# A GRU feeding a FitzHugh-Nagumo RK4 network: the cubic term added by TensorE through an identity matrix, one reduction instead of two operations on each sum, and the GRU's matmul pairs dealt out as 32, 26, 24 and 14

## The chip, the cores and the metric

The kernel runs on the 8 cores of one Trainium2 chip. The batch of 64 is split into 8 rows per core, and no core talks to another. The metric is the device time of the slowest core in microseconds (us). Engines are called PE (TensorE), DVE (VectorE), ACT (ScalarE) and POOL (GpSimd).

## The reference

```python
def cell(h, x):                       # GRU, 64 steps, D = 512
    gi = x @ W_ih + b_ih
    gh = h @ W_hh + b_hh
    i_r, i_z, i_n = jnp.split(gi, 3, axis=-1)
    h_r, h_z, h_n = jnp.split(gh, 3, axis=-1)
    r = jax.nn.sigmoid(i_r + h_r)
    z = jax.nn.sigmoid(i_z + h_z)
    n = jnp.tanh(i_n + r * h_n)
    h_new = (1.0 - z) * n + z * h
...
def _derivative(q, p, drive, coupling, bias):
    i_couple = jnp.tanh(q) @ coupling.T
    dq = q - q ** 3 / 3.0 - p + drive + i_couple + bias
    dp = EPSILON * (q + ALPHA - BETA * p)
...
x = x + gru(cond_2048, x)             # then RK4 over the 64 steps, drive = x[t]
x = x + rk4(cond_2048, cond_2048, x)  # q clipped to +-20 after each step
```

Each of the 64 time steps has one GRU cell and one RK4 step. The RK4 step has four derivatives, one behind the other, and each needs tanh(q) times the 512x512 coupling matrix before the next q can be formed.

## The kernel before

Features lie on the partitions, 512 as 4 groups (KC) of 128, and 8 batch rows are the columns, so a state is 128x32. A *stage* is one derivative: n = 4t + s with s = 0 to 3. For accuracy near float32 every product is split: weights and moving data are each a high and a low f16 part. The moving tile `mov` (and `hmov` for the GRU) is 32 columns wide for each multiplication, mostly zeros around the 8 high and 8 low columns.

On PE, `stage` issues 16 matmuls with the low weights (they need only `th_done`, the high part of tanh, in two halves) and then 16 with the high weights, which for the first output half wait also for `tl_done`, the low part, again in two halves. It counts `cur_sum` after output half 0 and after half 1. Between stages PE runs the next GRU cell: `candidate_sums`, `reset_sums` and `update_sums` are 16 tile pairs (32 matmuls) each, behind stages 3, 0 and 1. Behind stage 2 there is no filling. In 12 of the steps a `late_input_row` (12 matmuls of 256 columns) stands there; it makes the input side of the GRU for the second half of the sequence.

A stage outside PE: DVE adds the low columns of the bank to a prepared `base` (`add_low`, tile `part`), then the high columns (`next_q`, tile `q` or `qraw`), for each half. ACT makes tanh twice for each half: once into `mov` as f16 (high part, `th_done`), once into `t32` (tile `t` in the trace). DVE subtracts the two (`low_tanh`, `tl_done`). In the meantime DVE makes `sq` = q squared, `v` (the cubic polynomial) and `base` = v + linear terms; POOL and ACT make most linear terms `lin`, the p state (`zs`, `zterm`) and parts of the GRU.

Every engine runs its instructions in the order in which they are written. DVE's order is the loop `for t in range(T)` at lines 777 to 849, with 53 operations a step. In the loop, the waits between engines are semaphores; one operation may start while the one before it is still in flight, unless it waits for its result. Most DVE operations are recorded under line 597 (`stt`) and must be told apart by their tiles.

## Time and profile before

| | |
|---|---|
| time, median of 3 runs | 474.88 us (474.36 to 475.83) |
| profiled execution, its own time | 473.93 us |
| its span (slowest core) | 472.1 us (cores 468.6 to 472.1) |
| busy: PE, DVE, ACT, POOL | 87%, 91%, 63%, 47% |
| granted TensorE clock, mean by core | 0.972 to 0.983 |

The span is from the first to the last instruction, and the profiled time is 1.8 us more. The first 40 us load and split weights; the loop of 64 steps runs from about 40 us to 470 us. A timeline row gives start, duration, engine, line, operation, tiles; "x16" merges equal neighbours, and then the duration is that of the whole run. Durations overlap, so the distance from start to start is what an operation costs in a full queue.

### The profile page before, as it was taken

How to read it: one execution, taken by the hardware profiler on the slowest of the kernel's cores; microseconds unless marked ns; L12 is line 12 of the kernel's file. 1: busy time of each engine (PE TensorE's matmuls, PEld its weight loads, DVE VectorE, ACT ScalarE, POOL GpSimd, SP SyncE). 2: the span in 40 equal slices, each digit the busy share in tenths (PEclk: the TensorE clock that was granted, in tenths of full speed). 3: DMA queues.
4: the chain of work that ended last, by engine and by line, in shares of the span. 5: the costliest groups of instructions: out<-in, count | busy, mean ns of one | idle time of the engine just before them, and what ended most of it. 6: DMA issues, size and time to landing. Idle time of an engine off the chain costs nothing.

```text
span 472.1 us, 37247 instructions; the slowest of 8 cores (468.6 to 472.1 us)
## 1 busy us (share of the span) xinstructions
PE 412.0 (87%) x14624; PEld 400.2 (85%) x14624; DVE 429.8 (91%) x3429; ACT 296.7 (63%) x2039; POOL 221.6 (47%) x914
## 2 busy tenths in 40 slices
PE   0776969999999999999889888899888898888894
PEld 0676868999999999999889888889888898888894
DVE  2677986999999999999999999999999999999996
ACT  3675554666666666666666666666666666666663
POOL 0002663554455444544555454555454555455553
PEclk9997798999999999999999999999999999999996
DMA  6970000000000000000000000000000000000000
GB/s 149 327 240 3 6 3 3 1 13 1 1 1 1 13 1 1 1 13 1 3 5 1 13 1 1 1 13 1 1 2 0 13 1 1 1 13 1 1 1 13
DMA packets 5835, 10.21 MB, mean 22 GB/s; under 512 B 896, under 2 KB 1920, under 8 KB 5760
## 3 DMA queue, kind: packets, MB, share of 16 engines
...
q14 instruction: 60, 0.49, 0.4%
q8 instruction: 15, 0.25, 0.2%
HBM read 8.42 MB, written 1.05 MB: 20 GB/s over the span
## 4 chain that ended last, share of the span: by engine, by line
PE 73%; DVE 16%; ACT 4%; issue 3%; DMA 2%; SPq 1%; POOL 1%; POOLq 0%; DVEq 0%
PE cur L275 39%; PE rn_b L249 10%; PE rn_b L251 10%; PE x_b L227 5%; DVE part L597 4%; DVE q L597 3%; PE z_b L251 3%; PE z_b L249 3%; ACT mov L417 3%; PE cur L227 2%; DMA wih_raw<-in_w_ih 2%; DVE mov L677 2%; DVE lin L597 2%; DVE z L597 1%; DVE base L597 1%
## 5 line engine op out<-in xcount | busy, mean ns | idle before, releaser
L275 PE MATMUL cur<-mov,cpl_lo 128*128 128x32 f16 x4096 | 143.6, 177 | 36.1 <-ACT mov L417 33.2
L275 PEld LDWEIGHTS cur<-mov,cpl_lo 128*128 128x128 f16 x4096 | 122.7, 96 | 42.2 <-ACT mov L417 38.7
L275 PE MATMUL cur<-mov,cpl_hi 128*128 128x32 f16 x4096 | 147.1, 177 | 0.9 <-DVE mov L677 0.9
L275 PEld LDWEIGHTS cur<-mov,cpl_hi 128*128 128x128 f16 x4096 | 126.0, 96 | 1.6 <-DVE mov L677 1.3
L249 PE MATMUL rn_b<-hmov,whh_lo 128*128 128x32 f16 x2048 | 118.6, 176 | 0.0
L251 PE MATMUL rn_b<-hmov,whh_hi 128*128 128x32 f16 x2048 | 118.6, 176 | 0.0
L417 ACT ACTIVATE mov<-q 128x16 f16<-128x16 f32 x384 | 80.3, 209 | 50.9 <-DVE q L597 46.2
L249 PEld LDWEIGHTS rn_b<-hmov,whh_lo 128*128 128x128 f16 x2048 | 108.5, 96 | 0.0
L251 PEld LDWEIGHTS rn_b<-hmov,whh_hi 128*128 128x128 f16 x2048 | 108.4, 95 | 0.0
L597 DVE SCALAR_TENSOR_TENSOR part<-cur,base 128x16 f32<-128x16 f32 x512 | 86.4, 174 | 11.8 <-PE cur L275 11.2
L677 DVE TENSOR_TENSOR mov<-t,mov 128x16 f16<-128x16 f32 x512 | 90.8, 177 | 5.9
L501 POOL TENSOR_TENSOR zs<-zs,zterm 128x32 f32<-128x32 f32 x192 | 48.2, 251 | 65.3 <-ACT zterm L375 65.3
L418 ACT ACTIVATE t<-q 128x16 f32<-128x16 f32 x384 | 77.2, 201 | 0.0
L249 PE MATMUL z_b<-hmov,whh_lo 128*128 128x32 f16 x1024 | 59.5, 177 | 0.0
L251 PE MATMUL z_b<-hmov,whh_hi 128*128 128x32 f16 x1024 | 59.5, 177 | 0.0
L417 ACT ACTIVATE mov<-qraw 128x16 f16<-128x16 f32 x128 | 26.8, 209 | 51.4 <-DVE qraw L597 51.4
L597 DVE SCALAR_TENSOR_TENSOR q<-cur,part 128x16 f32<-128x16 f32 x384 | 58.9, 169 | 0.0
L249 PEld LDWEIGHTS z_b<-hmov,whh_lo 128*128 128x128 f16 x1024 | 54.4, 96 | 0.0
L251 PEld LDWEIGHTS z_b<-hmov,whh_hi 128*128 128x128 f16 x1024 | 54.3, 95 | 0.0
L501 POOL TENSOR_TENSOR lin<-lin,lin_term 128x32 f32<-128x32 f32 x192 | 47.9, 249 | 9.7 <-DVE hn L597 0.4
L597 DVE SCALAR_TENSOR_TENSOR v<-sq,q 128x32 f32<-128x32 f32 x256 | 51.4, 201 | 0.0
L691 DVE TENSOR_TENSOR sq<-q 128x32 f32<-128x32 f32 x256 | 51.3, 200 | 0.0
...
## 6 DMA issues: line engine op xcount, KB each, us to landing
...
```

What stands on the lines that cost most here:

```text
L227: last = nc.tensor.matmul(out_cols, wp, xp, start=start and k == e == 0, stop=False, skip_group_check=True)
L249: nc.tensor.matmul(slot[:, WITH_LOW_WEIGHTS], whh[1][:, k, m * P:(m + 1) * P], hmov[:, k, WITH_LOW_WEIGHTS], start=first and i == k == 0, ...
L251: last = nc.tensor.matmul(slot[:, WITH_HIGH_WEIGHTS], whh[0][:, k, m * P:(m + 1) * P], hmov[:, k, WITH_HIGH_WEIGHTS], start=False, stop=Fa ...
L275: return nc.tensor.matmul(slot[:, cols], wp[:, k, m * P:(m + 1) * P], t[:, k, cols], start=start, stop=False, skip_group_check=True)
L417: nc.scalar.activation(mov[n % 2][:, k0:k1, HI], src[:, k0:k1, :], ACT.Tanh).then_inc(th_done, 1)
L418: nc.scalar.activation(t32[:, k0:k1, :], src[:, k0:k1, :], ACT.Tanh).then_inc(t32_done, 1)
L501: return nc.gpsimd.tensor_tensor(flat(o), flat(a), flat(b), op)
L597: return nc.vector.scalar_tensor_tensor(out=o, in0=a, scalar=k, in1=b, op0=op0, op1=op1)
L677: nc.vector.tensor_tensor(mov[n % 2][:, k0:k1, LO], t32[:, k0:k1, :], mov[n % 2][:, k0:k1, HI], ALU.subtract).then_inc(tl_done, 1)
L691: nc.vector.tensor_tensor(flat(sq), flat(q[s]), flat(q[s]), ALU.mult).then_inc(sq_done, 1)
```

## The change

For each stage, three things that DVE did move or merge.

- The linear terms are written into PSUM: DVE (`lay_sum`, `lay_first_sum`) puts them into 8 columns (LAID) beside the 8 high and 8 low columns of each group, before PE's stage starts (`cur_laid`). The gate inputs of the GRU are laid in the same way by ACT (`lay`).
- The cubic polynomial is split into two f16 parts (`cubic_high`, `cubic_low`), and PE adds it with one matmul for each output half, through a 128x128 scaled identity matrix (`add_cubic`). The stage now counts `cur_sum` behind these. The first stands behind 12 of the high matmuls, the second behind 16.
- q is then one TENSOR_REDUCE over the three parts (16 outputs, 48 inputs) instead of two operations. The GRU's three gate sums are likewise one reduction each (32 outputs, 96 inputs) instead of two operations each.

The GRU's 48 tile pairs are dealt out anew: 16 pairs behind stage 3 (all low tiles first), 13 behind stage 0, 12 behind stage 1, 7 behind stage 2. The gates come in the order reset, candidate, update. The high part of h is now made on DVE instead of ACT. `next_z` and a new `state_side` stand between the last q of a step and the next step's `clip_q`. The 12 late input rows come four steps later, at the same place in a step. Scale factors are folded into constants. A step of DVE has 48 operations. With 8 more identity matmuls a step, PE has 232 matmuls of 32 columns instead of 224.

```diff
+            GRU_TILES = [(bank, 0, gate, i, k) for bank, gate in ((r_b, 0), (hn_b, 2), (z_b, 1)) for i, k in TILES]
+            FILL_TO = (16, 29, 41, 48)
...
+            def first_fill():
+                wait(gate_laid, "gate_laid")
+                wait(h_split, "h")
+                for j in range(FILL_TO[0]):
+                    low_tile(*GRU_TILES[j], start=j == 0)
+                wait(h_split, "h")
+                for j in range(FILL_TO[0]):
+                    last = high_tile(*GRU_TILES[j])
+                assert FILL_TO[0] == R_TILES
+                last.then_inc(r_sum, 1)
+            def fill(part):
+                for j in range(FILL_TO[part - 1], FILL_TO[part]):
+                    if j == RN_TILES:
+                        wait(gate_laid, "gate_laid")
+                    low_tile(*GRU_TILES[j], start=j in (R_TILES, RN_TILES))
+                    last = high_tile(*GRU_TILES[j])
+                    if j == RN_TILES - 1:
+                        last.then_inc(hn_sum, 1)
+                    if j == len(GRU_TILES) - 1:
+                        last.then_inc(z_sum, 1)
...
-                for kh, (k0, k1) in enumerate(HALVES):
-                    pe.wait_ge(th_done, 2 * n + kh + 1)
+                def add_cubic(mh):
+                    m0, m1 = HALVES[mh]
+                    o = banks[mh].rearrange("p (k c) -> p k c", c=CUR_SLOT)[:, :, AT_HI:AT_LAID]
+                    nc.tensor.matmul(o, identity[:, :], v_parts[:, m0:m1, :], start=False, stop=False,
+                                     skip_group_check=True).then_inc(cur_sum, 1)
+
+                wait(cur_laid, "cur_laid")
+                for k0, k1 in HALVES:
+                    wait(th_done, "th")
                     for mh, (m0, m1) in enumerate(HALVES):
                         for m in range(m0, m1):
                             for k in range(k0, k1):
                                 product(cpl[1], m, mh, k, WITH_LOW_WEIGHTS, start=m == m0 and k == 0)
 
-                for mh, (m0, m1) in enumerate(HALVES):
-                    for kh, (k0, k1) in enumerate(HALVES):
-                        if mh == 0:
-                            pe.wait_ge(tl_done, 2 * n + kh + 1)
-                        for m in range(m0, m1):
-                            for k in range(k0, k1):
-                                last = product(cpl[0], m, mh, k, WITH_HIGH_WEIGHTS)
-                    last.then_inc(cur_sum, 1)
-
+                (m0, m1), (m2, m3) = HALVES
+                for k0, k1 in HALVES:
+                    wait(tl_done, "tl")
+                    for m in range(m0, m1):
+                        for k in range(k0, k1):
+                            product(cpl[0], m, 0, k, WITH_HIGH_WEIGHTS)
+                for kh, (k0, k1) in enumerate(HALVES):
+                    for m in range(m2, m3):
+                        for k in range(k0, k1):
+                            product(cpl[0], m, 1, k, WITH_HIGH_WEIGHTS)
+                    if kh == 0:
+                        wait(v_split, "v")
+                        add_cubic(0)
+                add_cubic(1)
...
+            def lay(bank, source, done):
+                o = bank[:, 0:KC * SLOT].rearrange("p (k c) -> p k c", c=SLOT)[:, :, LAID]
+                nc.scalar.activation(o, source, ACT.Copy).then_inc(done, 1)
...
+                tanh(n + 3, 0, 0)
+                tanh(n + 3, 0, 1)
+                tanh(n + 3, 1, 0)
                 if more:
                     candidate(t + 1)
+                tanh(n + 3, 1, 1)
+                if more:
                     update_gate(t + 1)
-
-                tanh(4 * t + 3)
+                next_p_term(t, 4, q[3])
                 if t + 2 < T:
-                    high_h(t + 2)
-                next_p_term(t, 4, q[3])
...
+                    lay_update_input(t + 2)
...
+            def gate_parts(bank):
+                return bank[:, 0:KC * SLOT].rearrange("p (k c) -> p k c", c=SLOT)[:, :, AT_HI:SLOT].rearrange(
+                    "p k (part b) -> p k b part", part=3)
+            def reset_sums(g):
+                dve.wait_ge(r_sum, g + 1)
+                nc.vector.tensor_reduce(r1[:, :, :], gate_parts(r_b), mybir.AxisListType.X, ALU.add).then_inc(r1_done, 1)
...
+            def high_h(g):
+                dve.wait_ge(zd_done, g + 1)
+                nc.vector.tensor_tensor(hmov[:, :, HI], zd[:, :, :], n_gate[:, :, :], ALU.add).then_inc(h_split, 1)
...
+            def laid_in(s):
+                return cur_pair[s % 2][:, :].rearrange("p (k c) -> p k c", c=CUR_SLOT)[:, :, LAID]
+            def state_side(t):
                 if t > 0:
                     dve.wait_ge(z_done, t)
...
+                axpy(z_drive, z, H[0][0] * UNIT * Q_UNIT[0], drive_bias).then_inc(z_drive_done, 1)
+            def lay_first_sum(t):
+                dve.wait_ge(z_drive_done, t + 1)
+                dve.wait_ge(x1_done, t + 1)
+                stt(laid_in(0), x1[t % 2][:, :, :], c * UNIT, z_drive[:, :, :]).then_inc(cur_laid, 1)
+            def first_sum(t):
+                axpy(w1, x1[t % 2], c * UNIT, z_drive).then_inc(w1_done, 1)
+            def start_second_sum(t):
+                dve.wait_ge(w1_done, t + 1)
+                axpy(lin[1], z, term(1, 0), w1).then_inc(lin_done[1], 1)
+            def lay_sum(t, s):
+                if s == 1:
+                    dve.wait_ge(clip_done, t + 1)
+                dve.wait_ge(lin_done[s], s * (t + 1))
+                stt(laid_in(s), q[s - 1][:, :, :], term(s, s), lin[s][:, :, :]).then_inc(cur_laid, 1)
...
+            def cubic_high(n):
+                s = n % 4
+                stt(v_parts[:, :, 0:B], sq[:, :, :], LINEAR[s] * Q_UNIT[s] / (C_OUT[s] * IDENTITY), q[s][:, :, :],
+                    ALU.add, ALU.mult).then_inc(v_high_done, 1)
+            def cubic_low(n):
                 dve.wait_ge(v_done, n + 1)
...
-                axpy(base, v, -CUBE[s], lin[s]).then_inc(base_done, 1)
-            def add_low(n, hf):
-                k0, k1 = HALVES[hf]
...
-                stt(part[:, k0:k1, :], columns(cur[n % 2][hf], 1, k1 - k0), C_OUT[n % 4], base[:, k0:k1, :]).then_inc(part_done, 1)
+                dve.wait_ge(v_high_done, n + 1)
+                nc.vector.tensor_tensor(v_parts[:, :, B:], v[:, :, :], v_parts[:, :, 0:B], ALU.subtract).then_inc(v_split, 1)
             def next_q(n, hf):
                 k0, k1 = HALVES[hf]
                 o = q[n % 4 + 1] if n % 4 < 3 else qraw
-                dve.wait_ge(part_done, 2 * n + hf + 1)
-                stt(o[:, k0:k1, :], columns(cur[n % 2][hf], 0, k1 - k0), C_OUT[n % 4], part[:, k0:k1, :]).then_inc(q_done, 1)
+                dve.wait_ge(cur_sum, 2 * n + hf + 1)
+                parts = cur[n % 2][hf].rearrange("p (k c) -> p k c", c=CUR_SLOT)[:, :, AT_HI:SLOT].rearrange(
+                    "p k (part b) -> p k b part", part=3)
+                nc.vector.tensor_reduce(o[:, k0:k1, :], parts, mybir.AxisListType.X, ALU.add).then_inc(q_done, 1)
...
                     clip_q(t)
+                lay_first_sum(t)
+                square(n)
                 low_tanh(n, 0)
-                square(n)
+                first_sum(t)
+                cubic(n)
+                cubic_high(n)
                 low_tanh(n, 1)
-                cubic(n)
-                add_base(t, 0)
-                add_term(t, 1, 0)
-                add_low(n, 0)
-                add_low(n, 1)
+                cubic_low(n)
+                start_second_sum(t)
+                lay_sum(t, 1)
                 next_q(n, 0)
                 next_q(n, 1)
-                add_term(t, 1, 1)
 
                 square(n + 1)
                 low_tanh(n + 1, 0)
                 cubic(n + 1)
+                if more:
+                    reset_sums(t + 1)
+                cubic_high(n + 1)
                 low_tanh(n + 1, 1)
-                add_base(t, 1)
-                if more:
-                    if t + 1 == HALF_T:
-                        dve.wait_ge(gi_done, ITEMS + MG)
-                    reset_low(t + 1)
-                    state_side_low(t + 1)
-                    reset_high(t + 1)
-                add_low(n + 1, 0)
-                if more:
-                    state_side_high(t + 1)
-                add_low(n + 1, 1)
+                cubic_low(n + 1)
+                lay_sum(t, 2)
                 next_q(n + 1, 0)
                 next_q(n + 1, 1)
-                add_term(t, 2, 2)
 
                 square(n + 2)
                 low_tanh(n + 2, 0)
                 cubic(n + 2)
+                if more:
+                    state_sums(t + 1)
+                cubic_high(n + 2)
                 low_tanh(n + 2, 1)
-                if more:
-                    update_low(t + 1)
-                add_base(t, 2)
-                if more:
-                    update_high(t + 1)
-                add_low(n + 2, 0)
-                add_term(t, 3, 3)
-                add_low(n + 2, 1)
+                cubic_low(n + 2)
+                lay_sum(t, 3)
                 next_q(n + 2, 0)
-                if more:
-                    keep(t + 1)
                 next_q(n + 2, 1)
 
-                if more:
-                    new_h(t + 1)
                 square(n + 3)
+                if more:
+                    update_sums(t + 1)
                 low_tanh(n + 3, 0)
                 cubic(n + 3)
+                cubic_high(n + 3)
                 low_tanh(n + 3, 1)
+                cubic_low(n + 3)
+                if more:
+                    keep(t + 1)
+                    high_h(t + 1)
+                    new_h(t + 1)
+                next_q(n + 3, 0)
                 if t + 2 < T:
-                    low_h(t + 2)
-                add_base(t, 3)
-                if more:
-                    drive(t + 1)
-                add_low(n + 3, 0)
+                    dve.wait_ge(h_done, t + 2)
+                    low_h()
+                next_q(n + 3, 1)
                 if more:
                     next_z(t + 1)
-                add_low(n + 3, 1)
-                next_q(n + 3, 0)
-                next_q(n + 3, 1)
-                if more:
-                    first_sum(t + 1)
+                    state_side(t + 1)```

**DVE, stage 1 of a steady step.** This is all that DVE does from the q of stage 0 (`q2`) to the low part of tanh, and on to the end of the stage. `r`, `hn` are gate sums of the GRU, `v_parts` the split cubic, `mov1` the moving tile of the stage. Before:

```order
L597 SCALAR_TENSOR_TENSOR q2<-cur01,part 128x16
L597 SCALAR_TENSOR_TENSOR lin2<-q1,lin2 128x32
L691 TENSOR_TENSOR sq<-q2 128x32
L677 TENSOR_TENSOR mov1<-t32,mov1 128x2x8
L597 SCALAR_TENSOR_TENSOR v<-sq,q2 128x32
L677 TENSOR_TENSOR mov1<-t32,mov1 128x2x8
L597 SCALAR_TENSOR_TENSOR base<-v,lin2 128x32
L597 SCALAR_TENSOR_TENSOR r0<-rn_b,gi 128x32
```

Now:

```order
L819 TENSOR_REDUCE q2<-cur0 128x16 x2
L696 SCALAR_TENSOR_TENSOR sq<-q2 128x32
L781 TENSOR_TENSOR mov1<-t32,mov1 128x2x8
L696 SCALAR_TENSOR_TENSOR v<-sq,q2 128x32
L719 TENSOR_REDUCE r1<-r_b 128x32
L696 SCALAR_TENSOR_TENSOR v_parts<-sq,q2 128x4x8
L781 TENSOR_TENSOR mov1<-t32,mov1 128x2x8
L811 TENSOR_TENSOR v_parts<-v,v_parts 128x4x8
L696 SCALAR_TENSOR_TENSOR cur0<-q2,lin3 128x4x8
```

Between the two low parts of tanh (`mov1<-t32,mov1`) one operation stood, `v`; now three stand there, one of them a reduction of the GRU.

**DVE, from the last q of a step to the second low part of tanh in the next.** `mov0` is the moving tile of stage 0, `x1` the drive. Before:

```order
L597 SCALAR_TENSOR_TENSOR qraw<-cur10,part 128x16
L597 SCALAR_TENSOR_TENSOR qraw<-cur11,part 128x16
L597 SCALAR_TENSOR_TENSOR w1<-z,E 128x32
L683 TENSOR_SCALAR q1<-qraw 128x32
L677 TENSOR_TENSOR mov0<-t32,mov0 128x2x8
L691 TENSOR_TENSOR sq<-q1 128x32
L677 TENSOR_TENSOR mov0<-t32,mov0 128x2x8
```

Now:

```order
L819 TENSOR_REDUCE qraw<-cur1 128x16
L823 TENSOR_SCALAR z<-zs 128x32
L696 SCALAR_TENSOR_TENSOR z_drive<-z,drive_bias 128x32
L787 TENSOR_SCALAR q1<-qraw 128x32
L696 SCALAR_TENSOR_TENSOR cur0<-x1_1,z_drive 128x4x8
L696 SCALAR_TENSOR_TENSOR sq<-q1 128x32
L781 TENSOR_TENSOR mov0<-t32,mov0 128x2x8
L696 SCALAR_TENSOR_TENSOR w1<-x1_1,z_drive 128x32
L696 SCALAR_TENSOR_TENSOR v<-sq,q1 128x32
L696 SCALAR_TENSOR_TENSOR v_parts<-sq,q1 128x4x8
L781 TENSOR_TENSOR mov0<-t32,mov0 128x2x8
```

Four operations lay between the last `qraw` and the second low part; nine lie there now, and the first row shown stands behind a `low_h` that was earlier in the stage before.

**PE, one coupling stage.** The rows are matmuls by weights. Before:

```order
L275 MATMUL cur10<-mov1,cpl_lo 128x32 x4
L275 MATMUL cur11<-mov1,cpl_lo 128x32 x4
L275 MATMUL cur10<-mov1,cpl_lo 128x32 x4
L275 MATMUL cur11<-mov1,cpl_lo 128x32 x4
L275 MATMUL cur10<-mov1,cpl_hi 128x32 x8
L275 MATMUL cur11<-mov1,cpl_hi 128x32 x8
```

Now:

```order
L335 MATMUL cur1<-mov1,cpl_lo 128x32 x16
L335 MATMUL cur1<-mov1,cpl_hi 128x32 x12
L341 MATMUL cur1<-v_parts,identity 128x2x16
L335 MATMUL cur1<-mov1,cpl_hi 128x32 x4
L341 MATMUL cur1<-v_parts,identity 128x2x16
```

The first half of the sum was complete with the 8th high matmul; now it is complete with the matmul behind the 12th.

## Rows read from the trace of the kernel before

**Rows 1.** The page's busy time of each engine.

```profile
PE 412.0 (87%) x14624; PEld 400.2 (85%) x14624; DVE 429.8 (91%) x3429; ACT 296.7 (63%) x2039; POOL 221.6 (47%) x914
```

**Rows 2.** Windows: busy time by engine, granted clock, DMA share, GB/s.

```profile
62.00:461.00 399.00, 366.97 (x13573) 359.59 (x13569) 380.96 (x3175) 256.19 (x1867) 203.82 (x845) 1.00 0.01 4
40.00:62.00 22.00, 18.94 (x658) 18.09 (x659) 20.43 (x154) 12.22 (x90) 13.11 (x47) 0.69 0.02 5
```

**Rows 3.** POOL's timeline, the residual that it adds once a step; a late input row lies between the first two.

```profile
127.02 0.28 POOL L514 TENSOR_TENSOR x<-xr,h 128x32 f32<-128x32 f32 x1 [0.79 <-DVE h L650]
...
133.99 0.28 POOL L514 TENSOR_TENSOR x<-xr,h 128x32 f32<-128x32 f32 x1 [0.80 <-DVE h L650]
...
247.49 0.28 POOL L514 TENSOR_TENSOR x<-xr,h 128x32 f32<-128x32 f32 x1 [0.79 <-DVE h L650]
...
253.96 0.28 POOL L514 TENSOR_TENSOR x<-xr,h 128x32 f32<-128x32 f32 x1 [0.78 <-DVE h L650]
```

**Rows 4.** PE's timeline, stage 2 and the start of stage 3.

```profile
252.31 0.55 PE L275 MATMUL cur<-mov,cpl_lo 128*128 128x32 f16 x16
252.71 0.55 PE L275 MATMUL cur<-mov,cpl_hi 128*128 128x32 f16 x16
...
253.87 0.58 PE L275 MATMUL cur<-mov,cpl_lo 128*128 128x32 f16 x16 [0.60 <-ACT mov L417]
```

**Rows 5.** ACT's timeline, the first tanh of stage 1 and of stage 3.

```profile
250.38 0.22 ACT L417 ACTIVATE mov<-q 128x16 f16<-128x16 f32 x1 [0.37 <-DVE q L597]
250.50 0.20 ACT L418 ACTIVATE t<-q 128x16 f32<-128x16 f32 x1
...
253.59 0.22 ACT L417 ACTIVATE mov<-q 128x16 f16<-128x16 f32 x1 [0.21 <-DVE q L597]
```

**Rows 6.** DVE's timeline, stage 1; eleven operations start from 250.74 to 251.79.

```profile
250.18 0.29 DVE L597 SCALAR_TENSOR_TENSOR q<-cur,part 128x16 f32<-128x16 f32 x2
...
250.51 0.19 DVE L691 TENSOR_TENSOR sq<-q 128x32 f32<-128x32 f32 x1
250.74 0.18 DVE L677 TENSOR_TENSOR mov<-t,mov 128x16 f16<-128x16 f32 x1
250.83 0.18 DVE L597 SCALAR_TENSOR_TENSOR v<-sq,q 128x32 f32<-128x32 f32 x1
250.95 0.18 DVE L677 TENSOR_TENSOR mov<-t,mov 128x16 f16<-128x16 f32 x1
...
251.79 0.29 DVE L597 SCALAR_TENSOR_TENSOR q<-cur,part 128x16 f32<-128x16 f32 x2
```

**Rows 7.** DVE's timeline, from the end of stage 2 to stage 0 of the next step.

```profile
253.12 0.17 DVE L597 SCALAR_TENSOR_TENSOR part<-cur,base 128x16 f32<-128x16 f32 x1
...
253.39 0.17 DVE L597 SCALAR_TENSOR_TENSOR q<-cur,part 128x16 f32<-128x16 f32 x1
253.47 0.18 DVE L644 TENSOR_TENSOR zd<-zg,hmn 128x32 f32<-128x32 f32 x1
...
253.69 0.19 DVE L650 TENSOR_TENSOR h<-zd,n_gate 128x32 f32<-128x32 f32 x1
...
254.21 0.16 DVE L677 TENSOR_TENSOR mov<-t,mov 128x16 f16<-128x16 f32 x1
...
254.73 0.17 DVE L597 SCALAR_TENSOR_TENSOR part<-cur,base 128x16 f32<-128x16 f32 x1
...
255.03 0.29 DVE L597 SCALAR_TENSOR_TENSOR qraw<-cur,part 128x16 f32<-128x16 f32 x2
...
255.85 0.16 DVE L677 TENSOR_TENSOR mov<-t,mov 128x16 f16<-128x16 f32 x1
```

**Rows 8.** DVE's groups by form, 221 to 461 us: busy, mean ns of one.

```profile
L597 DVE SCALAR_TENSOR_TENSOR E<-x,drive_bias 128x32 f32<-128x32 f32 x37 | 9.0, 244 | 0.0
...
L597 DVE SCALAR_TENSOR_TENSOR r<-rn_b,gi 128x32 f32<-128x32 f32 x37 | 6.8, 184 | 0.0
```

**Rows 9.** DVE's timeline before the loop, one wide operation.

```profile
39.84 0.68 DVE L597 SCALAR_TENSOR_TENSOR cpl_lo<-cpl_raw,cpl_hi 128x512 f16<-128x512 f32 x1
```

408 lines of the change are left out of this document (210 added, 198 removed).

## The prediction

> **What bounds the kernel now.** I read the page's busy times first. DVE is at 91% and PE at 87% [rows 1]; so either could be the limit, and the shares can't say which. The granted clock is 1.00 from 62 to 461 us [rows 2], so the clock is no part of it. Next the steps: POOL adds the residual once a step, and those marks lie 6.47 to 6.48 us apart, 6.97 where a late input row falls between them [rows 3]. 63 such distances are nearly the whole run, so the question is what one step costs, stage by stage.
>
> The q of one stage follows the q of the stage before: 250.18, 251.79 [rows 6], 253.39, 255.03 [rows 7]. That is 1.61, 1.60 and 1.64 us, and 1.63 by subtraction for stage 0. PE's timeline shows 16 matmuls in 0.40 us, 0.025 each [rows 4]. So 64 matmuls (a stage and 32 of filling) are 1.61 us: PE is full at three of the four boundaries. At stage 3, which has no filling ahead, PE is free at 253.11 (252.71 + 0.40) and starts at 253.87, released by ACT's tanh [rows 4]. The hole is 0.76 us, and the stage is no longer than the others. So there is a chain that takes about 1.6 us too, with PE full or not. It goes: q, tanh, low part of tanh, high matmuls, `part`, q.
>
> Its links, from start to start:
> - q to tanh: 0.20 [rows 5, 6]. This is the operation's 0.17 and 0.03. Tanh to PE: 0.28 (253.59 to 253.87) [rows 4, 5].
> - tanh to t32 0.12, t32 to the low part 0.24 [rows 5, 6].
> - q to the *second* low part of tanh, which I call L: 0.77 in stage 1 [rows 6], 0.82 in stages 3 and 0 [rows 7].
> - the 8th high matmul (252.71 + 7 x 0.025) to `part` at 253.12: 0.235 [rows 4, 7].
> - L to `part`: 0.52 (254.21 to 254.73) [rows 7]. Three matmuls and 0.235 lie in it, so L to PE is 0.21.
> - DVE to DVE with a dependence: 0.22 (`zd` to `h`) [rows 7]. Without one, eleven starts in 1.05 us, 0.105 each; 0.09 behind a 16-column operation [rows 6].
>
> **The change, part by part.** Zero in each stage is the start of the first q reduction.
>
> *What goes.* `part` to q took 0.27 to 0.30 and is gone. `cur_sum` for half 0 now needs 8 matmuls behind L's wait, then the identity matmul, instead of 3 further ones: +5 x 0.025. So L to the next q is 0.52 + 0.125 = 0.645, where it was 0.82 to 0.84: about 0.19 us saved in each stage, 0.75 a step.
>
> *The reduction's price* is not in the trace. 16 to 512 columns take DVE from 0.17 to 0.68 us [rows 7, 9], about 1.03 ns a column. A reduction that reads 48 should then take 0.205 and hold the queue 0.125; one that reads 96, 0.25 and 0.17. The lower end is that it costs what 16 and 32 outputs cost now (0.17 and 0.18). The upper end adds 0.065 to each, the worst that an operation of this width shows on average (244 against 184 ns) [rows 8]. I take the middle, since one input a cycle is what the wide row shows.
>
> *What happens to L.* DVE works in order, and more now stands ahead of the second low part.
> - Stage 1: second reduction 0.13, `sq` 0.37, first low part 0.595 (0.235 + 0.12 + 0.24), `v` 0.685, gate reduction 0.79, `v_parts` 0.96, L = 1.065. Stage 2 is alike. Each: 1.065 + 0.645 = 1.71.
> - Stage 3: filling of 14 ends so that `z_sum` reaches DVE at 0.475 (-0.085 + 13 x 0.025 + 0.235); gate reduction 0.475, low part 0.645, `v` 0.735, `v_parts` 0.84, L = 0.945: 1.59. Behind L come the low cubic 1.06, `keep` 1.165, `high_h` 1.385 (dependent), `new_h` 1.49, and q can't start before 1.595. So 1.60.
> - Stage 0: `low_h` 0.125, second reduction 0.23, `next_z` 0.355, `state_side` 0.57 (it waits for z), `clip_q` 0.675, `lay_first_sum` 0.79 (it waits for `state_side`), `sq` 0.895, low part 1.00, w1 1.09, `v` 1.195, `v_parts` 1.30, L = 1.405: 2.05. PE can begin this stage at 1.00, and would have to begin by 1.115; it is not what waits longest.
>
> The sum is 1.71 + 1.71 + 1.60 + 2.05 = 7.07 us a step against 6.48: +0.59, over 63 steps +37 us.
>
> *Edits at nothing.* The 8 identity matmuls are 0.2 us of PE a step. PE's work is 232 x 0.025 = 5.8 us, under 7.07, so they hide in its holes; were PE the bound, they would cost 13 us. The identity matmul waits for the low cubic: ready at about 1.18 + 0.21 = 1.39 in stage 1, and PE is there at 1.475. ACT keeps 31 operations a step and idles a third of it. POOL keeps 14. `lay_sum` is written most of a stage ahead of use. Behind `lay_first_sum`'s wait on DVE stand all of stage 0's operations, L among them: counted above.
>
> *Late rows.* A row adds 0.49 now and fills a hole of 0.76, so it is 1.25 us long. With 14 matmuls of filling ahead, PE would be free at 0.265 + 1.25 = 1.515 instead of beginning at 0.515: 1.00 late, of which 0.14 was spare before L's wait. That is 0.86 instead of 0.49, for 12 rows +4.4 us. *Before the loop* `high_h` and `low_h` stand ahead of the last weight operation, and z and the laid sum ahead of stage 0: estimated +0.5.
>
> Sum: 473.9 + 37.2 + 4.4 + 0.5 = 516.0. The profiled execution is 0.95 us under the median of the runs shown, so 516 to 517; I take 516.
>
> With the cheap reduction L is 0.965, 0.965, 0.89, 1.35: 6.76 a step, and 496. With the dear one it is 1.195, 1.195, 1.01, 1.535 (stage 3 then waits for `new_h`, 1.66): 7.52, and 544.
>
> The Trainium skill (VectorE: DVE Perf Modes, Rules for kernel authors) says to minimise the count of chained DVE operations, as fusing or dropping semaphores doesn't help. By it alone 48 operations for 53 would be a gain, the fourth rival below. It also says there that tensor_reduce is the slowest DVE operation; no row here shows one.
>
> **The rivals.**
> - *The intended gain, faster.* If the three operations between the low parts did not hold L back, and L stayed near 0.8, the chain would be 1.45 and PE would decide: 66, 60 and 58 matmuls are 1.65, 1.50, 1.45, and stage 3 0.515 + 28 x 0.025 + 0.235 = 1.45. That is 6.05 a step, -27 us, +6 for late rows: 454. The point that decides is the sum of the four Ls: below 3.90 (6.48 - 4 x 0.645) it is faster. It is 3.2 now, 4.48 in my forecast, 4.17 with free reductions. For it speaks that ACT could deliver t32 in time; against it, that starts on a full DVE queue are evenly 0.105 apart.
> - *The new h comes late.* The first filling waits for `high_h`: PE has it at 1.595, and is idle from 1.515. There is 0.32 left before stage 0 suffers; beyond that each 0.1 is 6 us. If the update gate, its sigmoid and `keep` take 0.5 longer than counted: 527.
> - *The clock.* It is 1.00 in the loop and was 0.69 at its start, after PE had waited for weights [rows 2]. PE's busy share falls to about 5.8 of 7.07. Were a tenth of the loop granted the lower level (0.05 a matmul, 11.6 us a step), that is (11.6 - 7.07) x 6.4, 29 us more: 545. Against it: in the loop now PE has a hole of 0.76 each step and keeps 1.00.
> - *DVE's total decides.* Five operations fewer are -0.525 us a step, the reductions' extra columns +0.46: 470. Against it: the chain's holes, which the total doesn't see.
> - *No difference*: what L loses is what the tail gains. It would need Ls that sum to 3.9.
>
> **How the numbers follow.** The forecast, with the reduction anywhere between its ends, has 0.76; late h 0.05; the clock 0.05; the intended gain 0.07; DVE's total 0.04; no difference 0.03. About 0.3% is what a measurement of this kernel can tell from no change. Slower is the sum of the first three, 0.86; same 0.03; faster 0.11. The range takes both ends of the reduction with 2 to 4 us around them: 494 to 548. It leaves out the three cases of 0.14 and a part of the clock's.
>
> **What would show it.** In the profile after: q to q about 1.71 in stages 1 and 2, 1.60 in stage 3 and near 2.05 in stage 0; the second low part 1.05 behind q in stage 1 and 1.4 in stage 0; PE idle inside the stages, released by DVE's low part; TENSOR_REDUCE of 128x16 at 0.205 and of 128x32 at 0.25. It is wrong if PE runs through without holes, if the reductions are far outside 0.17 to 0.32, or if PE waits longest for `v_parts` or `hmov`.

## The result

The changed kernel takes 555.37 us (median of four executions, 555.03 to 558.58) against 474.62 us for the kernel before on the same chip (473.98 to 475.83). The ratio is 1.172, with a 95% interval of 1.1685 to 1.1755. So it is slower, as forecast, but by 81 us and not by 41: the forecast was 516, its range 494 to 548. The profiled execution took 555.03 us; its cores span 550.6 to 553.1 us. The kernels below ran on several chips, on which the kernel before took 474 to 477 us; so where two of them are compared "by the ratios", it is the difference of their ratios to the kernel before, times 474.6 us.

### The profile page after: what moved, and what is told of

It reads as the page before. It is cut to its first block, busy times and chain, and to the rows that moved or that the text cites. A ratio compares the mean times of both kernels' runs of the same rounds, so it can differ in the third digit from the quotient of the medians.

```text
span 553.1 us, 38243 instructions; the slowest of 8 cores (550.6 to 553.1 us)
## 1 busy us (share of the span) xinstructions
PE 485.0 (88%) x15136; PEld 450.0 (81%) x15136; DVE 449.9 (81%) x3112; ACT 293.9 (53%) x2040; POOL 227.8 (41%) x916
## 4 chain that ended last, share of the span: by engine, by line
DVE 44%; PE 41%; issue 9%; ACT 3%; DMA 2%; SPq 1%; DVEq 0%; POOL 0%; POOLq 0%
PE cur L335 20%; DVE mov L781 6%; PE z_b L267 5%; PE z_b L273 4%; DVE cur L696 4%; PE x_b L247 4%; DVE v L696 3%; DVE q L819 3%; DVE v_parts L696 3%; DVE sq L696 3%; DVE v_parts L811 3%; DVE qraw L819 3%; DVE zd L739 3%; PE cur L247 2%; DVE z L734 2%
## 5 line engine op out<-in xcount | busy, mean ns | idle before, releaser
L335 PE MATMUL cur<-mov,cpl_hi 128*128 128x32 f16 x4096 | 186.2, 180 | 8.2 <-DVE mov L781 1.6
L335 PEld LDWEIGHTS cur<-mov,cpl_hi 128*128 128x128 f16 x4096 | 148.4, 98 | 24.6 <-DVE mov L781 12.2
L496 ACT ACTIVATE mov<-q 128x16 f16<-128x16 f32 x384 | 79.7, 207 | 149.6 <-DVE q L819 149.6
L335 PE MATMUL cur<-mov,cpl_lo 128*128 128x32 f16 x4096 | 146.3, 180 | 14.4 <-DVE cur L696 6.3
L335 PEld LDWEIGHTS cur<-mov,cpl_lo 128*128 128x128 f16 x4096 | 125.7, 98 | 21.8 <-issue 8.3
L781 DVE TENSOR_TENSOR mov<-t,mov 128x16 f16<-128x16 f32 x512 | 92.4, 180 | 3.7
L819 DVE TENSOR_REDUCE q<-cur 128x16 f32<-128x48 f32 x384 | 63.5, 206 | 25.8 <-PE cur L341 25.6
L267 PE MATMUL z_b<-hmov,whh_lo 128*128 128x32 f16 x1024 | 67.9, 177 | 17.4 <-issue 17.4
L341 PE MATMUL cur<-v_parts,identity 128*128 128x32 f16 x512 | 80.0, 182 | 0.4 <-DVE v_parts L811 0.4
L267 PEld LDWEIGHTS z_b<-hmov,whh_lo 128*128 128x128 f16 x1024 | 57.9, 96 | 19.7 <-issue 19.7
L267 PE MATMUL hn_b<-hmov,whh_lo 128*128 128x32 f16 x1024 | 69.0, 181 | 0.0
L273 PE MATMUL hn_b<-hmov,whh_hi 128*128 128x32 f16 x1024 | 69.0, 181 | 0.0
L273 PE MATMUL z_b<-hmov,whh_hi 128*128 128x32 f16 x1024 | 67.9, 177 | 0.0
L593 POOL TENSOR_TENSOR lin<-w,lin_term 128x32 f32<-128x32 f32 x128 | 33.5, 262 | 70.3 <-ACT lin_term L438 68.2
L273 PEld LDWEIGHTS hn_b<-hmov,whh_hi 128*128 128x128 f16 x1024 | 58.7, 99 | 0.0
L267 PEld LDWEIGHTS hn_b<-hmov,whh_lo 128*128 128x128 f16 x1024 | 58.7, 99 | 0.0
L273 PEld LDWEIGHTS z_b<-hmov,whh_hi 128*128 128x128 f16 x1024 | 57.7, 96 | 0.0
L696 DVE SCALAR_TENSOR_TENSOR sq<-q 128x32 f32<-128x32 f32 x256 | 52.0, 203 | 6.7
L811 DVE TENSOR_TENSOR v_parts<-v,v_parts 128x32 f16<-128x32 f32 x256 | 52.3, 204 | 3.7 <-issue 0.7
```

The costliest lines, as they stand in the source:

```text
L267: nc.tensor.matmul(slot[:, WITH_LOW_WEIGHTS], whh[1][:, k, m * P:(m + 1) * P], hmov[:, k, WITH_LOW_WEIGHTS], start=start, stop=False, skip ...
L273: return nc.tensor.matmul(slot[:, WITH_HIGH_WEIGHTS], whh[0][:, k, m * P:(m + 1) * P], hmov[:, k, WITH_HIGH_WEIGHTS], start=False, stop=Fa ...
L335: return nc.tensor.matmul(slot[:, cols], wp[:, k, m * P:(m + 1) * P], t[:, k, cols], start=start, stop=False, skip_group_check=True)
L341: nc.tensor.matmul(o, identity[:, :], v_parts[:, m0:m1, :], start=False, stop=False, skip_group_check=True).then_inc(cur_sum, 1)
L496: nc.scalar.activation(mov[n % 2][:, k0:k1, HI], src, ACT.Tanh, scale=Q_UNIT[s]).then_inc(th_done, 1)
L593: return nc.gpsimd.tensor_tensor(flat(o), flat(a), flat(b), op)
```

## The profile after

The page's busy rows and its row of granted clock, for [rows 1, 2]:

```profile
PE 485.0 (88%) x15136; PEld 450.0 (81%) x15136; DVE 449.9 (81%) x3112; ACT 293.9 (53%) x2040; POOL 227.8 (41%) x916
...
PEclk9987778888898888898988877897878888898985
```

DVE has 317 operations fewer and went from 91% to 81%, PE only from 87% to 88%, and the whole is 17% longer. So chains and waits decide, not the totals of busy time. POOL's residual, once a step, for [rows 3]:

```profile
302.76 0.26 POOL L606 TENSOR_TENSOR x<-xr,h 128x32 f32<-128x32 f32 x1 [0.45 <-DVE h L748]
310.93 0.26 POOL L606 TENSOR_TENSOR x<-xr,h 128x32 f32<-128x32 f32 x1 [0.46 <-DVE h L748]
318.29 0.26 POOL L606 TENSOR_TENSOR x<-xr,h 128x32 f32<-128x32 f32 x1 [0.45 <-DVE h L748]
326.43 0.26 POOL L606 TENSOR_TENSOR x<-xr,h 128x32 f32<-128x32 f32 x1 [0.46 <-DVE h L748]
```

The steps alternate: 8.17, 7.36, 8.14 us. (Once the late input rows are past, the long steps are nearly all 8.05 to 8.17 and the short ones 7.36 to 7.47.) I had forecast one length, 7.07. PE's timeline shows what the long step has, between stage 2 and stage 3 (for [rows 4]):

```profile
306.08 0.36 PE L335 MATMUL cur<-mov,cpl_hi 128*128 128x32 f16 x8 [0.16 <-DVE mov L781]
...
308.06 0.19 PE L341 MATMUL cur<-v_parts,identity 128*128 128x32 f16 x1
308.10 0.25 PE L335 MATMUL cur<-mov,cpl_hi 128*128 128x32 f16 x4
308.20 0.18 PE L341 MATMUL cur<-v_parts,identity 128*128 128x32 f16 x1
308.93 0.19 PE L267 MATMUL z_b<-hmov,whh_lo 128*128 128x32 f16 x1 [0.55 <-issue]
...
309.48 0.65 PE L335 MATMUL cur<-mov,cpl_lo 128*128 128x32 f16 x16
```

In the first row, in stage 1, PE waits for DVE's low part of tanh, as forecast. But from 308.20 to 308.93 PE issues nothing and waits for no engine: "issue". In the code `forget()` stands there, which sets six semaphores back, ahead of `fill(3)`, whose seven pairs end the update gate's sums. The page of waits says how often, and who waits in turn (us in total, times, longest):

```profile
DVE z L734 <- PE z_b L273: 19.7, 31, 0.7
...
PE z_b L267 <- issue: 17.4, 31, 0.6
```

31 times is once in two steps. DVE's timeline of stages 3 (from 300.85), 0, 1, 2, and the next stage 3 with the hole (for [rows 6, 7]):

```profile
300.85 0.33 DVE L819 TENSOR_REDUCE q<-cur 128x16 f32<-128x48 f32 x2 [0.17 <-PE cur L341]
...
301.78 0.23 DVE L781 TENSOR_TENSOR mov<-t,mov 128x16 f16<-128x16 f32 x1
301.97 0.19 DVE L811 TENSOR_TENSOR v_parts<-v,v_parts 128x32 f16<-128x32 f32 x1
302.08 0.27 DVE L739 TENSOR_TENSOR zd<-zg,hmn 128x32 f32<-128x32 f32 x1
302.39 0.19 DVE L743 TENSOR_TENSOR hmov<-zd,n_gate 128x32 f16<-128x32 f32 x1
302.50 0.18 DVE L748 TENSOR_TENSOR h<-zd,n_gate 128x32 f32<-128x32 f32 x1
302.60 0.20 DVE L819 TENSOR_REDUCE qraw<-cur 128x16 f32<-128x48 f32 x1
...
303.98 0.17 DVE L781 TENSOR_TENSOR mov<-t,mov 128x16 f16<-128x16 f32 x1
...
304.27 0.19 DVE L696 SCALAR_TENSOR_TENSOR lin<-z,w 128x32 f32<-128x32 f32 x1
304.56 0.20 DVE L696 SCALAR_TENSOR_TENSOR cur<-q,lin 128x32 f32<-128x32 f32 x1
304.67 0.32 DVE L819 TENSOR_REDUCE q<-cur 128x16 f32<-128x48 f32 x2
...
306.52 0.33 DVE L819 TENSOR_REDUCE q<-cur 128x16 f32<-128x48 f32 x2 [0.17 <-PE cur L341]
...
307.48 0.18 DVE L696 SCALAR_TENSOR_TENSOR v_parts<-sq,q 128x32 f16<-128x32 f32 x1
307.58 0.17 DVE L781 TENSOR_TENSOR mov<-t,mov 128x16 f16<-128x16 f32 x1
307.76 0.24 DVE L811 TENSOR_TENSOR v_parts<-v,v_parts 128x32 f16<-128x32 f32 x1
...
308.29 0.34 DVE L819 TENSOR_REDUCE q<-cur 128x16 f32<-128x48 f32 x2 [0.17 <-PE cur L341]
...
309.50 0.26 DVE L734 TENSOR_REDUCE z<-z_b 128x32 f32<-128x96 f32 x1 [0.65 <-PE z_b L273]
309.68 0.17 DVE L781 TENSOR_TENSOR mov<-t,mov 128x16 f16<-128x16 f32 x1
```

Here the stages take 1.75, 2.07, 1.85 and 1.77 us. In the last rows DVE stands 0.65 us before the update gate's reduction, and everything behind it in the queue, the low tanh of stage 3 first, comes late with it.

To compare kernels I took, for each, the distances between the q reductions and from each to the second low tanh (L), as medians over the steps from 221 to 461 us:

| kernel | stage 0 | stage 1 | stage 2 | stage 3 | L in 0, 1, 2, 3 |
|---|---|---|---|---|---|
| forecast | 2.05 | 1.71 | 1.71 | 1.60 | 1.405, 1.065, 1.065, 0.945 |
| changed kernel | 2.07 | 1.79 | 1.77 | 1.75; 2.45 or 2.48 with the hole | 1.38, 1.07, 1.06, 0.94 without the hole |
| e1, no set-back | 2.07 | 1.76 | 1.77 | 1.75 | 1.38, 1.05, 1.06, 0.94 |
| e7, e1 and no identity | 2.07 | 1.74 | 1.68 | 1.75 | 1.38, 1.05, 1.06, 0.93 |
| e12, e1 and less POOL | 2.07 | 1.71 | 1.77 | 1.68 | 1.38, 1.05, 1.06, 0.94 |
| e15, e7 and e12 | 2.07 | 1.68 | 1.69 | 1.66 | 1.38, 1.05, 1.06, 0.93 |
| e5, low tanh early | 2.07 | 1.66 | 1.66 | 1.75 | 1.38, 0.80, 0.81, 0.95 |
| e16, e5 and no identity | 2.07 | 1.49 | 1.55 | 1.76 | 1.38, 0.80, 0.92, 0.96 |

The Ls were forecast to 0.03 us. What follows them, and the hole, were not.

## The experiments

**e1: no set-back.** PE's loop is written out, so that its semaphores need none.

```diff
-                if forgets:
-                    forget()
...
-            with pe.Fori(0, (ROWS_FROM - LOOP_FROM) // 2):
+            for _ in range((ROWS_FROM - LOOP_FROM) // 2):
```

> The changed kernel with PE's two-step loops written out for all steps, so that PE never sets its semaphores back (forget) and never branches. Theory A (the set-back stands ahead of the seven pairs behind stage 2 and holds them, the update sum and with it DVE's queue, once in two steps): every step 7.4 us instead of 7.4 and 8.07 in turn, 31 x 0.67 = 21 us less, 534 us, and the granted clock back near 1.0. Rival B (the long steps come from the clock's lower level, and this from the identity matmuls and their waits): long and short steps stay, about 555 us.

Measured 534.40 us, ratio 1.1207 (1.1176 to 1.1237). The marks are evenly apart now:

```profile
307.82 0.26 POOL L604 TENSOR_TENSOR x<-xr,h 128x32 f32<-128x32 f32 x1 [0.46 <-DVE h L746]
315.18 0.26 POOL L604 TENSOR_TENSOR x<-xr,h 128x32 f32<-128x32 f32 x1 [0.45 <-DVE h L746]
322.54 0.26 POOL L604 TENSOR_TENSOR x<-xr,h 128x32 f32<-128x32 f32 x1 [0.46 <-DVE h L746]
```

7.36 us each. Without the set-backs and the loop's branch the time is 21 us shorter, 24 by the ratios.

**e2: the set-back in each step.**

```diff
                 first_fill()
-                to_third()
+                to_third(True)
                 if input_row_of is not None:
```

> The changed kernel with the set-back of the semaphores (forget) in both steps of the loop body instead of one. Theory A: all steps 8.07 us, 21 us more, 576 us. A smaller rise, up to 5 us, if the loop's branch and not the set-back makes the hole of 0.7 us. Rival B: 555 us.

Measured 580.72 us, 1.2158 (1.2128 to 1.2187). Each step is now a long one: the same price a second time, 22 us by the ratios, 25 by the times. The loop branches no oftener here than in the changed kernel, so the price is the set-back's and not the branch's.

**e13: the set-back moved behind the pairs.**

```diff
                 stage(2)
+                fill(3)
                 if forgets:
                     forget()
-                fill(3)
```

> The changed kernel with its loop, and one line moved: the six semaphore set-backs stand behind the pairs that follow stage 2's product, not ahead of them. Theory: the hole of a second step has two ends, the update sum that comes late to DVE and stage 3's product that comes late to the next linear terms. The move takes the first away, the set-back's own time on PE stays ahead of stage 3: of 0.68 us about 0.35 is given back, 31 x 0.35 = 11 us, 544 us, a ratio of about 1.147. Rival 1: only the late update sum costs, then all of the 21 us comes back: 534 us, 1.125. Rival 2: the set-back costs the same wherever it stands: 555 us, 1.17.

Measured 548.24 us, 1.1556 (1.153 to 1.1581): 8 us back by the ratios, of 21 to 24. PE's last pair now starts at 307.03 and stage 3 at 308.01, after 0.81 us idle, though ACT had begun the tanh for it at 307.00 and PE needs it only 0.28 later [rows 4, 5]:

```profile
308.01 0.57 PE L335 MATMUL cur<-mov,cpl_lo 128*128 128x32 f16 x16 [0.81 <-ACT mov L496]
```

The name behind it is only the last semaphore seen; in the waits of this kernel PE's weight load stands before stage products with `PEld cur L335 <- issue: 34.1, 53, 1.0`, in the changed kernel with 8.3 us and 34 times. So the place decides about a third of the price, and the rest is PE's own time in front of stage 3. Rival 1, that all comes back, and rival 2, that nothing does, both fell.

**e9: the kernel before, with PE written out.** Here the edit of e1 is made to the old kernel, which sets three semaphores back.

> The kernel before, with PE's two-step loops written out and so without its set-backs and branches. Theory A: there the set-back stood ahead of stage 3, where PE waits 0.6 to 0.76 us for tanh in any case, so it was hidden: within 2 us of the kernel before. Rival: a set-back costs 0.67 us wherever it stands, 20 us less than before, 455 us.

Measured 480.94 us, 1.0074 (1.0057 to 1.009). Nothing is gained. In the kernel before the set-back stands where PE has 0.76 us to wait anyway [rows 4]. Only every second step of it has one, and yet its steps are equal. The next mark of the kernel before, behind those at 247.49 and 253.96 [rows 3], is

```profile
260.44 0.28 POOL L514 TENSOR_TENSOR x<-xr,h 128x32 f32<-128x32 f32 x1 [0.78 <-DVE h L650]
```

The two steps are 6.47 and 6.48 us, so the set-back costs nothing there. Writing the loop out costs 3.5 us by the ratios in this kernel: many of its steps still take 6.47 us, others 6.6 to 6.9. What lengthens these was not tested, nor whether the other written-out kernels carry such a cost; e1's steps are 7.36 with few exceptions.

**e3: the low tanh first, in every stage.**

```diff
                 cubic(n + 1)
-                if more:
-                    reset_sums(t + 1)
-                cubic_high(n + 1)
                 low_tanh(n + 1, 1)
+                cubic_high(n + 1)
+                if more:
+                    reset_sums(t + 1)
```

> The changed kernel with DVE's second low part of tanh placed directly behind the cubic v in all four stages, ahead of the gate reduction and of v_parts. Theory A (PE waits for DVE's operation in DVE's order): q to q in stages 1 and 2 falls from 1.85 and 1.77 to about 1.65, where the split cubic takes over as the limit (v_parts, its low part, PE: 1.6 to 1.65); stages 3 and 0 stay at 1.75 and 2.05, since the new h and the split cubic hold them. 0.3 us a step, 536 us. Rival B: no change, 555 us, as DVE's work is the same.

Measured 559.92 us, 1.1738 (1.1708 to 1.1768): nothing gained. Stages 1 and 2 fell to 1.66 and 1.67, but stage 0 rose from 2.07 to 2.24 and stage 3, without the hole, from 1.75 to 1.90. DVE's queue is in order: what lets the tanh pass comes later itself, here the cubic's parts and, in stage 3, the new h. The 536 us expected had stages 3 and 0 stay as they were.

**e5: the same in stages 1 and 2 alone**, with PE written out.

> PE's program written out as in the run without set-backs (534 us), and DVE's second low part of tanh directly behind v in stages 1 and 2 alone; stages 3 and 0 keep their order. Theory A: q to q in stages 1 and 2 is 1.67 instead of 1.85 and 1.76, stages 3 and 0 stay at 1.75 and 2.07: 0.27 us a step, 517 us. Rival: what stages 1 and 2 win is given back in 3 and 0 whatever their order, 534 us.

Measured 521.28 us, 1.0955 (1.0886 to 1.1024). That is 12 us less than e1, not 17. L fell by 0.25 us, the stage by 0.10: something else ended it. DVE's timeline of its stage 1, and PE's identity matmul in it:

```profile
301.23 0.32 DVE L817 TENSOR_REDUCE q<-cur 128x16 f32<-128x48 f32 x2
...
302.03 0.17 DVE L779 TENSOR_TENSOR mov<-t,mov 128x16 f16<-128x16 f32 x1
...
302.41 0.19 DVE L809 TENSOR_TENSOR v_parts<-v,v_parts 128x32 f16<-128x32 f32 x1
...
302.89 0.33 DVE L817 TENSOR_REDUCE q<-cur 128x16 f32<-128x48 f32 x2 [0.18 <-PE cur L341]
```

```profile
302.66 0.19 PE L341 MATMUL cur<-v_parts,identity 128*128 128x32 f16 x1
```

There is a second chain: q, low part of the cubic at 1.18, identity matmul 0.25 later, the next q 0.23 later, 1.66 in all.

**e7: no identity matmul**, otherwise e1.

```diff
-                    if kh == 0:
-                        wait(v_split, "v")
-                        add_cubic(0)
-                add_cubic(1)
+                    last.then_inc(cur_sum, 1)
```

> PE's program written out (534 us), without the identity matmuls and their wait; DVE still makes v_parts. The cubic term is left out of q, so the values differ. Theory A: only stage 2 waited for v_parts, by 0.06 us, and half 0 is complete one matmul earlier (0.025 a stage): 5 to 10 us less, 524 to 529. Rival B (the identity matmuls set the stage's time): 25 us less or more.

Measured 523.86 us, 1.1015 (1.0947 to 1.1083): 9 us less than e1. Stage 2 falls to 1.68, where 1.71 was forecast.

**e16: e5 without the identity matmuls.**

> e5 (PE's steps written out, the second low tanh directly behind v in stages 1 and 2) without the identity matmuls, so the cubic term is missing from q. Theory: in e5 stages 1 and 2 took 1.66 us each because the identity matmul waited for the low part of the cubic, which came 1.19 us behind q, and not for the low tanh, which came 0.80 behind it. Without the wait stage 2 is 0.80 + 0.645 = 1.45 us and stage 1 is PE's 64 matmuls, 1.60: 7.15 - 0.27 = 6.88 us a step, 521 - 17 = 504 us, a ratio of about 1.06. Rival: DVE's queue behind the low tanh holds the next q where it is, and only the identity's own 0.05 us goes: steps of 7.1 us, 518 us, 1.09.

Measured 508.22 us, 1.0645 (1.0622 to 1.0667), 15 us less than e5. Stages 1 and 2 fall to 1.49 and 1.55, though the low cubic is as late as ever:

```profile
300.90 0.32 DVE L814 TENSOR_REDUCE q<-cur 128x16 f32<-128x48 f32 x2
...
302.08 0.19 DVE L806 TENSOR_TENSOR v_parts<-v,v_parts 128x32 f16<-128x32 f32 x1
...
302.44 0.32 DVE L814 TENSOR_REDUCE q<-cur 128x16 f32<-128x48 f32 x2
```

So it is the wait for the low cubic that keeps those stages at 1.66.

**e12: six of POOL's operations left out**, otherwise e1.

```diff
                 else:
-                    pool.wait_ge(zs_done, 4 * t + i)
-                    tt(zs, zs, zterm[of], ALU.add).then_inc(zs_done, 1)
+                    pool.sem_inc(zs_done, 1)
```

> The changed kernel with PE's steps written out, from which six of POOL's fourteen operations a step are left out (the three additions of the z state and the three of the linear terms; their signals are still given), so those parts of the recurrence are missing from the values. Theory: POOL's operations that run beside the chain's on DVE lengthen these by 0.05 to 0.1 us each, which makes some 0.2 of the 0.29 us a step between the steps measured (7.36) and those predicted (7.07): 63 x 0.2 = 13 us less than the 534 us of PE written out, a ratio to the kernel before of about 1.093. Rival: DVE's own order makes it, POOL's operations lie beside it at no cost: within 3 us of 534, a ratio of about 1.12.

Measured 526.21 us, 1.1097 (1.1073 to 1.112), 5 us less than e1 by the ratios and 8 by the times. The steps are 7.23 us for 7.36, and 63 x 0.13 is 8: less than the 13 expected, more than the 3 of the rival. The mechanism is there, and smaller. DVE's group of `zd`, which starts the new h, in e1 and in e12 (221 to 461 us; busy, mean ns):

```profile
L737 DVE TENSOR_TENSOR zd<-zg,hmn 128x32 f32<-128x32 f32 x32 | 8.6, 268 | 0.0
```

```profile
L735 DVE TENSOR_TENSOR zd<-zg,hmn 128x32 f32<-128x32 f32 x32 | 6.2, 193 | 0.0
```

In e1 POOL's `zs` starts 0.03 us before it, as at 302.05 and 302.08 in the changed kernel; in e12 it is gone, and stage 3 is 0.07 us shorter. Stage 1 is 0.05 us shorter too: there the second low tanh takes 0.23 us in e1 (from 303.42) and 0.17 in e12 (from 261.72). The low part of the cubic, though, is 205 ns in both.

**e6: six operations more on POOL**, otherwise e1.

```diff
+            def spare():
+                tt(idle_b, idle_a, idle_a, ALU.add).then_inc(idle_done, 1)
```

> PE's program written out (534 us), and six additions of the usual 128x32 size on POOL in each step whose result nobody reads. Theory: an operation of POOL lengthens the DVE operation that overlaps it by about 0.07 us; about half of the six fall on the chain: 0.2 us a step, 547 us. Rival C (the long DVE operations have another cause, and POOL itself has time to spare): within 3 us of 534.

Measured 536.83 us, 1.1318 (1.1235 to 1.1401), some 5 us more, with an interval as wide as that, where 13 were expected. The steps are 7.44 us for 7.36, and 63 x 0.08 is 5; the low cubic's mean rose from 205 to 234 ns, that of `zd` from 268 to 285.

**e15: e7 and e12 in one.**

> e7 and e12 in one: the changed kernel with PE's steps written out, without the identity matmuls (so the cubic term is missing from q) and without six of POOL's fourteen operations (so parts of the z state and of the linear terms are missing). Theory: the two parts lie at different places (the identity matmul's wait ends stage 2, POOL's neighbours lengthen stages 1 and 3), so they add up: stages of 1.68, 1.68, 1.68 and 2.07, 7.11 us a step, which is the predicted 7.07; 534.4 - 63 x 0.25 = 519 us, a ratio to the kernel before of 1.088 to 1.092. Rival: both take away the same wait, and the time stays at e7's, a ratio of 1.10.

Measured 518.02 us, 1.0841 (1.0816 to 1.0866), 17 us less than e1 by the ratios, where the two alone gave 9 and 5. The steps, into which the difference between chips does not come, are 0.27 us shorter, and those of e7 and e12 alone 0.12 and 0.13. So the two parts add up, and the rival, one wait taken away twice, falls:

```profile
300.01 0.26 POOL L600 TENSOR_TENSOR x<-xr,h 128x32 f32<-128x32 f32 x1 [0.70 <-DVE h L741]
307.10 0.26 POOL L600 TENSOR_TENSOR x<-xr,h 128x32 f32<-128x32 f32 x1 [0.70 <-DVE h L741]
```

7.09 us, against the 7.07 forecast; 1.0841 times 474.6 is 514.5, against 516. Without the set-back, the wait for the low cubic and six of POOL's operations, the forecast's sum holds. Its parts do not hold quite as well: stages 1 and 2 are 0.02 to 0.03 shorter than forecast, stages 0 and 3 0.02 and 0.06 longer.

**e8: pairs 32, 32, 32, 0**, otherwise e1.

```diff
-            FILL_TO = (16, 29, 41, 48)
+            FILL_TO = (16, 32, 48, 48)
```

> PE's program written out (534 us), with the pairs dealt out as before the change: 32, 32, 32 and 0 matmuls. Theory A: stages 1, 2 and 0 have room for 66 matmuls (1.65 us) and stage 3 waits for DVE, not for PE: within 3 us of 534. Rival: the filling of 14 behind stage 2 holds the update sum, and without it the step is 0.1 us or more shorter, 527 us or less.

Measured 529.21 us, 1.1143 (1.1071 to 1.1215), 3 us less than e1 by the ratios, which their intervals don't tell from nothing. An ordinary step is no shorter, 7.35 us and often a little more. But a step with a late input row takes mostly 7.76 us, where e1 has 8.12 to 8.45, since no filling stands ahead of the row. So how PE's filling is dealt out decides nothing in an ordinary step, and half of what a late row costs.

**e4: z earlier.** In stage 3, `next_z` goes ahead of `high_h`, `state_side` ahead of `new_h`.

> The changed kernel with next_z placed between keep and high_h, and state_side between high_h and new_h, instead of both behind the last q of the step. Theory A: stage 0 falls from 2.07 to about 1.84 since clip_q, the laid sum and all behind them start earlier; stage 3 grows by 0.1. 0.13 us a step, about 547 us. Rival: they were hidden by PE's wait for the laid sum, 555 us.

Measured 554.53 us, 1.1613 (1.1583 to 1.1643), 5 us less than the changed kernel by the ratios, 1 by the times. Stage 0 fell to 1.87, stage 3 rose to 1.92, so the short steps are 7.35 us and the long ones 8.02: moved, not removed. The 547 us expected counted only 0.1 us more in stage 3.

**e10, e11, e14: DVE's order made anew.** All three are written out, have the low tanh directly behind `v`, `lay_sum` ahead of the low cubic, and put `next_z` ahead of stage 3's q. In e10 the update gate is reduced in stage 2 (with e8's pairs), in e11 and e14 in stage 3. e14 differs from e11 by one move:

```diff
                 cubic_low(n + 1)
-                if more:
-                    state_sums(t + 1)
...
                 cubic_low(n + 2)
+                if more:
+                    state_sums(t + 1)
```

> The change's method kept (identity matmuls, laid sums, one reduction for q), PE written out, pairs 32, 32, 32 and 0, and DVE's order made for it: the second low part behind v everywhere, the gate reductions behind the low cubic in stages 0, 1 and 2, keep and the new h inside stage 3, state_side between the last q and clip_q; ACT makes candidate and update gate in stage 2. Theory A (the order and not the work made the stages long): 1.65 to 1.7 in stage 0, PE's 66 matmuls or 1.57 in 1, 2 and 3, together about 6.5 to 6.6 us a step, 475 to 485 us. Rival B (the method itself costs the time): above 510 us.

> As the run before, but with the change's own pairs 32, 26, 24 and 14 and the update reduction in stage 3. Theory A: stages 1 and 2 at 1.57, stage 0 at 1.75, stage 3 at 1.6 to 1.75 since keep waits for the late update gate: 6.5 to 6.7 us a step, 475 to 490 us, and it shows whether the filling of 14 is worth having.

> The order of e11 (z made in stage 3, pairs 32, 26, 24, 14, PE's steps written out), with the sum of the candidate's state parts moved from stage 1 to stage 2, behind the low part of the cubic. Theory: e11's stage 1 was held by that sum alone, which waited 0.56 us for PE's candidate tiles, and what was queued behind it on DVE came late with it. Without it the steps take 6.7 to 6.9 us: 490 to 500 us, a ratio of 1.03 to 1.05. Rival: another operation queued out of place waits in its stead, and the steps stay above 7.2 us: over 520 us, 1.09 or more. In neither case is it faster than the kernel before, whose steps take 6.48.

Measured 521.60 (1.0943, 1.0921 to 1.0964), 559.79 (1.1738, 1.1718 to 1.1757) and 531.39 us (1.123, 1.1184 to 1.1275): all three missed what was expected, 475 to 485, 475 to 490 and 490 to 500. In e11 a wait holds the queue:

```profile
300.88 0.26 DVE L721 TENSOR_REDUCE hn<-hn_b 128x32 f32<-128x96 f32 x1 [0.56 <-PE hn_b L273]
```

That wait is gone in e14, worth 24 us, but its steps are 7.37 us and not 6.8. Stage 1 of e14 shows why:

```profile
305.94 0.32 DVE L817 TENSOR_REDUCE q<-cur 128x16 f32<-128x48 f32 x2
...
306.62 0.29 DVE L694 SCALAR_TENSOR_TENSOR v<-sq,q 128x32 f32<-128x32 f32 x1
306.83 0.16 DVE L779 TENSOR_TENSOR mov<-t,mov 128x16 f16<-128x16 f32 x1
...
307.20 0.27 DVE L809 TENSOR_TENSOR v_parts<-v,v_parts 128x32 f16<-128x32 f32 x1
307.76 0.33 DVE L817 TENSOR_REDUCE q<-cur 128x16 f32<-128x48 f32 x2 [0.28 <-PE cur L341]
```

L is 0.89, early enough, but the low cubic starts at 1.26, and q is 0.56 behind it. With the orders I thought only of the low tanh. In e10 the low cubic starts 1.30, 1.26, 1.19 and 1.19 behind q, and the stages 0 to 3 are 1.80, 1.81, 1.77 and 1.67 (medians). By the medians, the shortest stage with identity matmuls in any of these kernels is 1.66; four of them are 6.64 us, more than the 6.48 of the kernel before. No version tried beats that kernel. Rival B of e10, that the method itself costs the time, is therefore not excluded, and whether another order could be faster stays open.

## Why the prediction was wrong

- **Missed: the set-back of PE's semaphores, 21 to 24 us.** It was not among the edits costed, neither at nothing nor otherwise. I had read `forget` as loop bookkeeping, free as before. But it has six semaphores now instead of three and stands on PE between stage 2 and its last pairs. PE stands 0.73 us where it needs 0.025, and 31 x 0.705 is 22 us. e1 and e2 show the price from both sides, the equal steps of the kernel before that the old one was hidden, e13 that about a third of it is the place. Whether six set-backs cost more than three would in that place was not measured.
- **Failed, among the edits at nothing:** "The identity matmul waits for the low cubic: ready at about 1.18 + 0.21 = 1.39 in stage 1, and PE is there at 1.475." In stage 2 the low cubic starts 1.24 behind q (306.52 to 307.76), 0.28 behind the `v_parts` that it reads, and the matmul at 1.54 (308.06). I had it start at 1.18, let it reach PE in 0.21 as a 16-column operation does, and left out that POOL's `rhn` starts beside it at 307.70. The stage is 1.77, not 1.71. e7 and e16 show the wait by taking it away: 9 and 15 us.
- **Mis-sized: stage 1, 1.71, was 1.79, and 1.76 without the set-back.** It is 1.71 where POOL's operations beside it are gone (e12), and 1.68 where the wait for the low cubic is gone too (e15).
- **Mis-sized: stage 3, 1.60, was 1.75.** The order of events was right: q can't start behind `new_h`. But the low cubic starts 0.19 and not 0.115 behind L, and `high_h` 0.31 and not 0.22 behind `keep`. e12 shows the latter to be POOL's `zs`.
- **Right by luck: stage 0, 2.07 against 2.05.** I added PE's tail of 0.645 to L, 1.405. L is 1.38, and what ends the stage is DVE's own queue: `lin` at 304.27, `lay_sum` (`cur<-q,lin`), which reads it, 0.29 later, and q 0.11 behind that, with no wait for PE in its row. In e7, without the identity matmul, the stage is 2.07 all the same. The wait of `lay_sum` for `lin` stood nowhere in the sum.
- **Right:** the reductions, 0.206 and 0.25 us against 0.205 and 0.25; the Ls; the tail, which without its identity matmul is 0.62 (0.63 in e7's stage 2 and in e15's stages 1 and 2).
- **The late rows.** A row adds 0.74 us in the changed kernel (8.81 for 8.07 between marks with a set-back between them) and not 0.86, 1.4 us less for 12. In e1, without the set-backs, it adds 0.76 to 1.1, and 0.89 in the mean.
- **The sum:** 516 + 22 (set-back) + 63 x 0.29 (7.36 for 7.07) - 1.4 = 555, against 555.4. It closes this well because smaller errors cancel: the first five steps grew by 2.7 us together, where the sum counts 5.8; the loop begins 1.6 us later and not 0.5; and many of the short steps are a little over 7.36.
- **The rivals.** The intended gain needed the four Ls to sum to 3.90 at most; they sum to 4.43. DVE's total did fall, by 317 operations, and did not decide: the rival that counted by it had 470 us, and even e1, without the set-back, is 12% slower than before. Its rule stands in the Trainium skill (VectorE: DVE Perf Modes, Rules for kernel authors): minimise the count of chained DVE operations. The trace goes against it here, since operations that were left stand ahead of the one that PE waits for. The clock did fall, as that rival had it, but my price for it was wrong, as the last section shows.
